# Inverse softmax sums of the quantised attentions: spread by fp32 selectors of 64 rows instead of three bf16 parts

## The chip, the core and the metric

The kernel runs on one core of one Trainium2 chip. The metric is the device time of one execution in microseconds, the median of several runs; the profile is one execution of its own.

## The reference, cut to what matters

Four transformer layers follow one another on x (8 batches of 256 tokens, 128 features). The third layer (L2 in the reference) has two attentions with 16 heads of 8 features whose weights are fake-quantised: a self attention over 256 keys (a1) and a cross attention over 64 context keys (a2).

```python
sim = jnp.einsum('bhid,bhjd->bhij', _fq(q, dq, 128.0, 8), _fq(k, dk, 128.0, 8)) * SCALE
attn = jax.nn.softmax(sim, axis=-1)
out = jnp.einsum('bhij,bhjd->bhid', _fq(attn, dw, 0.0, 8), _fq(v, dv, 128.0, 8))

def _fq(x, delta, zp, n_bits):
    xi = _round_ste(x / delta) + zp
    xq = jnp.clip(xi, 0.0, 2.0 ** n_bits - 1.0)
    return (xq - zp) * delta
```

Each softmax weight is divided by its sum before it is rounded to one of 256 levels, so the inverse of each sum has to reach every key's row at nearly fp32 accuracy ahead of the rounding. In the other attentions the sum divides the output instead; they are not touched.

## The kernel before

The eight batches are worked in two groups of four ("quads", four lanes l each); each group goes through all stages of `other_layers` in turn. Data stand transposed: features or keys on the partitions, the 256 queries of a lane along a row. TensorE, VectorE and ScalarE each run the same list of stages (`Stages`) with their own methods, in program order, and meet at semaphores (`sig[...]`, one count per event and lane). PSUM is two ring buffers of two banks (RING[0], RING[1]), used in turn or, in the long quantised attention, one for scores and one for spreads, and four single banks (BANK[0] to BANK[3]; the last two together are WIDE).

`long_levels` (L170) is the self attention a1. It runs eight steps k (lane k // 2, half h = k % 2, eight heads each), as a pipeline of three: step k makes the scores (`block`, four a step, TensorE at L951 and L956, exponential by ScalarE at L1366), step k-1 gets its softmax sums (`half_den`, L1043), their inverse (`invert`) and its multiplication (`spread`), step k-2 is converted to bf16 (`convert`, ScalarE, L1377) and weighs the values (`outs`, L983). Between them stand the row scores of the next lane (`rows`, L896), whose maxima VectorE takes (L1654); all of these go to the one buffer WIDE. Five row scores fall in an even k, three in an odd k, and none in k = 6 and 7. An odd k also turns the maxima of the next lane (`turn`, transposes at L926, copy MT at L1678, after the small operations at L1667 and L1669).

`short_attention` with `short_levels` (L216) is the cross attention a2: scores, exponentials (L1341) and sums for the four lanes, then `fours`, eight groups (lane l, g = 0 and 1) of a spread (L1094), a multiplication by VectorE (L1732), a conversion by ScalarE (L1384) and the weighing of the values two groups later (`fours_out`); VectorE scales a lane's output by L1718.

The part that the change touches:

- ScalarE makes the inverse as exp(-ln(sum)): `inverse` (L1343) waits for "den", writes LV (L1346) and then RS (L1348), [128, 256] in fp32 for one step or lane.
- VectorE cuts RS into three bf16 parts: `split` (L1683). TOP is the cast of RS (L1688), LESS its rest (L1690), NEXT the cast of the rest (L1693), and SPLIT (L1695) holds by row the first, second or third part; rows 0 to 7 of each group of eight carry the same sum, so that three of them can hold the three parts. The four instructions wait for each other.
- TensorE multiplies SPLIT by constant selectors: `spread` (L1054) in a1 and `fours` (L1089) in a2. Each has four matmuls, 128 rows by 128 columns on 256 queries, bf16. A selector `pick[:, u]` has ones in the three rows 16 u to 16 u + 2, so the sum of the three parts of one head arrives on all 128 partitions; `pick_pair` does so for two heads, 64 partitions each. In a1 they go to RING[1].
- VectorE multiplies the exponentials by what stands in the ring and writes the levels as bytes: L1712 in a1 (128 by 2048), L1732 in a2 (128 by 1024).

`spread(a, k, 0)` comes after block 2 and `spread(a, k, 1)` after block 3 and `turn`; each waits until the L1712 before it has read RING[1] (event "quantised"). VectorE has its own order: for a step the maximum of the first row scores, `split`, the next maximum, and so on. In a2 the split of lane 3 stands on VectorE ahead of the first L1732.

The selectors are constants: `constants()` builds one fp32 and one bf16 table, which SyncE loads to CF and CB. On its queue CF (345 KB) stands ahead of the vectors, x (1024 KB) and the first weights (320 KB), and counts to `loaded_x`; CB (4896 columns, 1224 KB) and the narrow matrices NW (384 columns, 192 KB) stand behind them and count to `loaded_b`. TensorE waits for `loaded_x`, folds some biases with VectorE's help (L1134 to L1136, last L1784), waits for `loaded_b` and begins with L689.

Of the kernel before, what the change touches and what calls it, by code (L numbers as in the profile page):

```python
# [8 lines left out]
BF16 = mybir.dt.bfloat16  # L9
# [8 lines left out]
LANES = 4  # L18
# [290 lines left out]
def constants():  # L309
# [17 lines left out]
    for v in range(2):  # L327
# [5 lines left out]
    small = np.zeros((P, 6), np.float32)  # L333
    small[:, 0], small[:, 1], small[:, 2] = 1e-5, 1e-30, 1e-6
    small[:, 3], small[:, 4] = feature % 8 != 0, feature % 8 == 2
    f32 = np.concatenate([center, mean, heads16, key_scale, heads8, ones_self.reshape(P, -1), ones_half.reshape(P, -1),
                          ones_pair.reshape(P, -1), ones_wide, small], 1)
# [32 lines left out]
    for row in (0, 64):  # L370
# [3 lines left out]
                          ends_q.reshape(P, -1), ends_k.reshape(P, -1), pick.reshape(P, -1), pick_pair.reshape(P, -1)], 1)  # L374
# [4 lines left out]
                 ones_pair=64, ones_wide=32, small=6)  # L379
B16_PARTS = dict(eye=P, fill=P, minus=8 * P, minus_pair=4 * P, dist=2 * P, tops=2 * P,  # L380
                 ends_q=QT * (ROWS - BIAS_AT), ends_k=QT * 16 * (ROWS - BIAS_AT), pick=8 * P, pick_pair=8 * P)
# [14 lines left out]
scaled grown carried spun gained given normed summed stream read queries kread qb kb klb km vb vread vq rowmax maxhi maxparts mt o top split  # L396
# [3 lines left out]
def build(nc, xT, ctxT, probsT, mask, maskT, weights, narrow, vectors, steps, biases, cf, cb, outT):  # L400
    with ExitStack() as ctx:
# [53 lines left out]
        TOP = sb("TOP", [P, S], BF16)  # L455
        LESS = sb("LESS", [P, S])
        NEXT = sb("NEXT", [P, S], BF16)
        SPLIT = sb("SPLIT", [P, LANES, S], BF16)
# [53 lines left out]
        pick = c["pick"].rearrange("p (u k) -> p u k", u=8)  # L512
        pick_pair = c["pick_pair"].rearrange("p (u k) -> p u k", u=8)
# [101 lines left out]
        def _(pe):  # L615
# [566 lines left out]
        def _(act):  # L1182
# [160 lines left out]
            def inverse(l, den, k, log):  # L1343

                act.wait_ge(*sig["den"].next("act", l))
                fn(LV[:, k, :], den[:, S:2 * S], ACT.Ln).then_inc(*sig[log].one(l))  # L1346
                act.wait_ge(*sig[log].next("act", l))
                fn(RS[:, k, :], LV[:, k, :], ACT.Exp, scale=-1.0).then_inc(*sig["inverse"].one(l))  # L1348

            def sums(a, l):  # L1350
                inverse(l, BANK[l], l, "den_read" if a.quant else "den_log")
# [17 lines left out]
            def invert(a, k):  # L1369
                inverse(k // 2, BANK[0], k % 4, "den_read")  # L1370
# [47 lines left out]
        def _(dve):  # L1418
# [264 lines left out]
            def split(l, k):  # L1683


                dve.wait_ge(*sig["inverse"].next("dve", l))
                whole = RS[:, k, :]
                v.tensor_copy(TOP[:, :], whole).then_inc(*sig["top"].one(l))  # L1688
                dve.wait_ge(*sig["top"].last())
                v.scalar_tensor_tensor(out=LESS[:, :], in0=TOP[:, :], scalar=f["small"][:, 3:4], in1=whole,  # L1690
                                       op0=ALU.mult, op1=ALU.subtract).then_inc(*sig["top"].one(l))
                dve.wait_ge(*sig["top"].last())
                v.tensor_copy(NEXT[:, :], LESS[:, :]).then_inc(*sig["top"].one(l))  # L1693
                dve.wait_ge(*sig["top"].last())
                v.scalar_tensor_tensor(out=SPLIT[:, k, :], in0=NEXT[:, :], scalar=f["small"][:, 4:5], in1=LESS[:, :],  # L1695
                                       op0=ALU.mult, op1=ALU.subtract).then_inc(*sig["split"].one(l))

            def sums(a, l):
                if a.quant:
                    split(l, l)  # L1700
# [4 lines left out]
            def invert(a, k):  # L1705
                split(k // 2, k % 4)
# [45 lines left out]
            e = Stages(base, context, rows, turn, cols, sums, nothing, parts, nothing, nothing, values, self_keys, nothing, nothing, invert, nothing,  # L1752
# [162 lines left out]
```

## Time and profile before

| | |
|---|---|
| median of 3 runs | 1231.11 us (1229.7 to 1251.04) |
| the profiled execution, its own time | 1231.94 us |
| its span | 1230.2 us |
| TensorE busy | 972.4 us (79%), 8426 matmul records |
| VectorE busy | 605.5 us (49%) |
| ScalarE busy | 579.9 us (47%) |
| TensorE's granted clock over the span, 1 is the full one | 0.886 |
| the long quantised attention a1, first and second quad | 361 to 472 us, 836 to 947 us |
| the steps of a2's `fours`, first quad | 515 to 529 us |

Times are in microseconds from the start of the span. Matmuls are pipelined and a record reaches to the end of its results, so records overlap: what one costs TensorE is the distance to the start of the next, not its duration. A fp32 matmul leaves two records. "64*128" is the tile of the array, here 64 rows by 128 columns. A line in brackets behind a row tells how long the engine had been idle and who released it.

### The profile page before, as it was taken

What the parts mean: (1) busy time and instruction counts of PE and PEld (TensorE: products, weight loads), DVE (VectorE), ACT (ScalarE), POOL (GpSimd) and SP (SyncE); (2) the same over time, 40 slices, a digit from 0 to 9 for tenths busy, and PEclk for the clock granted to TensorE, in tenths of its full rate; (3) what the DMA queues carried; (4) which work ended last, traced back from release to release, by engine and by line L of the source; (5) the groups of instructions that cost most, each with busy time, mean ns of one, the idle gap of its engine ahead of it and who ended that gap; (6) DMA issues with size and microseconds to landing.
All of it is one profiled execution on the core that took longest, in us unless ns stands there. A gap on an engine that the chain in (4) does not pass through costs nothing.

```text
span 1230.2 us, 19578 instructions
## 1 busy us (share of the span) xinstructions
PE 972.4 (79%) x8426; PEld 585.6 (48%) x8426; DVE 605.5 (49%) x1025; ACT 579.9 (47%) x1097; POOL 9.6 (1%) x16
## 2 busy tenths in 40 slices
PE   4989999999846765688689799946666669769897
PEld 3565455544522323266556465532233248546556
DVE  2352400105387775745740625376875763870423
ACT  2314233331644684455556252463666464547354
POOL 3000000000000000000000000000000000000000
PEclk9878999998868797798799998976987789789999
DMA  7200000000000000000000000000000000000000
GB/s 210 66 1 1 1 1 1 1 1 1 1 0 1 1 1 0 1 1 1 1 2 2 2 1 18 2 1 1 1 1 1 1 1 1 1 2 3 1 2 17
DMA packets 13444, 10.74 MB, mean 9 GB/s; under 512 B 11120, under 2 KB 12272, under 8 KB 12848
## 3 DMA queue, kind: packets, MB, share of 16 engines
q1 hardware_dynamic: 13360, 9.51, 2.7%
q8 instruction: 67, 1.10, 0.4%
q14 instruction: 17, 0.14, 0.0%
HBM read 8.46 MB, written 1.05 MB: 8 GB/s over the span
## 4 chain that ended last, share of the span: by engine, by line
PE 58%; DVE 28%; ACT 11%; issue 1%; DMA 1%; SPq 0%; DVEq 0%; ACTq 0%
DVE MX L1654 11%; PE BANKS L983 10%; PE BANKS L1173 7%; PE RING L1159 4%; PE RING L951 4%; PE RING L1110 4%; DVE R L1712 3%; PE RING L896 2%; PE BANKS L673 2%; PE RING L680 2%; PE BANKS L1124 2%; PE BANKS L1043 2%; PE RING L840 2%; ACT R L1366 2%; PE BANKS L675 2%; PE RING L956 1%
## 5 line engine op out<-in xcount | busy, mean ns | idle before, releaser
L1341 ACT ACTIVATE R<-RING 128x1024 f32<-128x1024 f32 (+1 forms) x112 | 104.5, 961 | 190.0 <-PE RING L956 162.9
L1654 DVE TENSOR_REDUCE MX<-RING 128x4 f32<-128x1024 f32 (+2 forms) x144 | 162.0, 1159 | 30.5 <-PE RING L840 16.0
L951 PE MATMUL RING<-Q,R 64*128 64x256 bf16 (+1 forms) x640 | 102.4, 368 | 23.1 <-ACT R L1366 19.2
L1366 ACT ACTIVATE R<-RING,QSC 128x1024 f32<-128x1024 f32 x64 | 71.1, 1111 | 85.0 <-PE RING L956 84.5
L896 PE MATMUL RING<-R,Q 64*128 64x512 f32 (+2 forms) x256 | 69.1, 620 | 50.2 <-DVE MX L1654 37.1
L1703 DVE TENSOR_TENSOR ON<-BANKS,RS 128x256 f32<-128x256 f32 x32 | 13.6, 425 | 186.5 <-ACT RS L1348 186.5
L1173 PE MATMUL BANKS<-CB 128*128 128x512 bf16 x250 | 97.4, 390 | 0.0
L983 PE MATMUL BANKS<-R 128*32 128x256 f32 (+1 forms) x1152 | 85.7, 379 | 13.7 <-ACT R L1384 6.5
L1411 ACT ACTIVATE HALVES<-RING 64x8 f32<-64x8 f32 x255 | 43.7, 171 | 98.9 <-PE RING L1159 98.9
L951 PEld LDWEIGHTS RING<-Q,R 64*128 64x128 bf16 (+1 forms) x640 | 42.3, 147 | 79.3 <-ACT R L1366 35.5
L1712 DVE TENSOR_TENSOR R<-R,RING 128x2048 uint8<-128x2048 f32 x32 | 73.1, 2284 | 13.1 <-PE RING L1060 12.7
L1159 PEld LDWEIGHTS RING<-HALVES,NW 64*64 64x64 f32 x510 | 47.9, 131 | 59.7 <-ACT HALVES L1411 58.8
L956 PE MATMUL RING<-MT,CB 64*128 64x256 bf16 x480 | 71.3, 303 | 0.0
L1159 PE MATMUL RING<-HALVES,NW 64*64 64x8 f32 x510 | 70.9, 210 | 0.0
L1654 DVE TENSOR_REDUCE MX<-BANKS 128x4 f32<-128x1024 f32 x48 | 58.6, 1221 | 19.7 <-PE BANKS L896 19.7
L840 PE MATMUL RING<-CB,SL 64*128 64x128 bf16 x1024 | 67.7, 229 | 0.0
L1110 PE MATMUL RING<-HN,W 128*128 128x256 f32 x256 | 60.5, 382 | 6.4 <-DVE HN L1439 5.5
L1377 ACT ACTIVATE R<-R 128x2048 bf16<-128x2048 uint8 x32 | 60.5, 1901 | 7.3 <-PE BANKS L983 7.3
L983 PE MATMUL BANKS<-R,CF 128*32 128x256 f32 x832 | 63.3, 380 | 0.0
L896 PEld LDWEIGHTS RING<-R,Q 64*128 64x128 f32 (+1 forms) x256 | 21.9, 190 | 80.4 <-issue 30.2
L1110 PEld LDWEIGHTS RING<-HN,W 128*128 128x128 f32 x256 | 48.0, 190 | 15.7 <-DVE HN L1439 7.2
L840 PEld LDWEIGHTS RING<-CB,SL 64*128 64x128 bf16 x1024 | 53.1, 100 | 4.7
(232 smaller groups left out, 1580.2 us busy)
## 6 DMA issues: line engine op xcount, KB each, us to landing
W<-in_weights SPq DMA_DIRECT2D x1, 1920.0 KB, 7.3
CB<-in_cb SPq DMA_DIRECT2D x1, 1224.0 KB, 8.6
XS<-in_xT SPq DMA_DIRECT2D x1, 1024.0 KB, 5.6
R<-in_maskT SPq DMA_DIRECT2D x2, 512.0 KB, 7.9
out<-XS SPq DMA_DIRECT2D x8, 128.0 KB, 2.0
W<-in_weights SPq DMA_DIRECT2D x1, 768.0 KB, 9.4
CX<-in_ctxT SPq DMA_DIRECT2D x2, 256.0 KB, 3.9
R<-in_mask SPq DMA_DIRECT2D x1, 512.0 KB, 5.3
```

What stands on the lines that cost most here:

```text
L840: last = mm(dst[:, t * P:(t + 1) * P], slope(h, v), dist[64 * (h % 2):64 * (h % 2) + 64, v], start=False, stop=(v == 1))
L896: last = mm(dst, q[side, t * P:(t + 1) * P], km[side, g * 512:g * 512 + n], start=True, stop=not a.mask)
L951: mm(dst, keys, q[side], start=True, stop=False)
L956: last = mm(dst, less, MT[side, l, :], start=False, stop=True)
L983: last = mm(dst[32 * j:32 * j + 32, at:at + S], wt, src_of(u, t), start=not written[l, j], stop=left[l, kind, j] == 0, skip_group_check=True)
L1110: last = mm(r[:, half * 512 + t * S:half * 512 + t * S + S], W[:, at:at + P], HN[:, l, :], start=True, stop=True)
L1159: mm(RING[t // 128][0:NS, (t % 128) * B:(t % 128) * B + B], at, H[:, t - 1, :], start=False, stop=(t % 64 == 63), skip_group_check=True).t ...
L1173: mm(BANK[1][:, :], c["eye"], CB[:, 0:512], start=True, stop=True)
L1341: fn(to, of, ACT.Exp, scale=scale_of(a, a.groups[gi])).then_inc(*sig["exp"].one(l))
L1366: fn(PT_HALF[:, k % 2, g * 1024:(g + 1) * 1024], RING[0][:, :], ACT.Exp, scale=scale_of(a, a.groups[0])).then_inc(*sig["exp"].one(l))
L1654: v.tensor_reduce(dst, src, AX.X, ALU.max).then_inc(*sig["rowmax"].one(l))
L1712: v.tensor_tensor(to.rearrange("p (u t q) -> p u t q", u=4, t=QT), PT_HALF[:, k % 2, ch * 2048:(ch + 1) * 2048].rearrange("p (u t q) -> p ...
```

## The change

The three parts go. `split`, its buffers TOP, LESS, NEXT and SPLIT and the events "top" and "split" are deleted; VectorE does nothing between RS and its next multiplication. TensorE reads RS itself, in fp32, once the new event "inverted" says that ScalarE has written it. The selectors are fp32, with a one in a single row, and each uses only 64 rows (partitions 0 to 63 or 64 to 127); a spread is still four matmuls of 256 queries, now in the order lower half, upper half, lower half, upper half, each half writing its own PSUM bank. Their places in the ring stay the same. The selectors move from the bf16 table (which loses 2048 columns of 2 bytes) to the fp32 table (which gains 1021 columns of 4 bytes on 128 rows).

```diff
+    pick = np.zeros((P, 4, P), np.float32)
+    pick_pair = np.zeros((P, 4, P), np.float32)
+    for at in (0, 64):
+        for u in range(4):
+            pick[at + 16 * u, u] = 1.0
+            pick_pair[at + 16 * u, u, :64] = 1.0
+            pick_pair[at + 16 * u + 8, u, 64:] = 1.0
...
-    pick = np.zeros((P, 8, P), np.float32)
-    pick_pair = np.zeros((P, 8, P), np.float32)
-    for u in range(8):
-        at = 16 * u
-        pick[at:at + 3, u] = 1.0
-        pick_pair[at:at + 3, u, :64] = 1.0
-        pick_pair[at + 8:at + 11, u, 64:] = 1.0
...
+            def spread_pairs(r, picks, sums, k):
+
+                for i in range(2):
+                    for b in range(2):
+                        side, u = slice(64 * b, 64 * b + 64), sums[2 * b + i] % 4
+                        last = mm(r[:, 512 * b + i * S:512 * b + i * S + S], picks[side, u, :], RS[side, k, :], start=True, stop=True)
+                return last
+
             def spread(a, k, ch):
                 l, h = divmod(k, 2)
                 if ch == 0:
-                    pe.wait_ge(*sig["split"].next("pe", l))
-                r = ring("quantised", l, 1)
-                for i in range(4):
-                    last = mm(r[:, i * S:i * S + S], pick[:, 2 * i + ch, :], SPLIT[:, k % 4, :], start=True, stop=True)
-                last.then_inc(*sig["spread"].one(l))
+                    pe.wait_ge(*sig["inverted"].next("pe", l))
+                spread_pairs(ring("quantised", l, 1), pick, [2 * i + ch for i in range(4)], k % 4).then_inc(*sig["spread"].one(l))
...
             def fours(a, l):
-                pe.wait_ge(*sig["split"].next("pe", l))
+                pe.wait_ge(*sig["inverted"].next("pe", l))
                 for g in range(2):
-                    r = ring("quantised", l)
-                    for i, u in enumerate(a.units[4 * g:4 * g + 4]):
-                        last = mm(r[:, i * S:i * S + S], pick_pair[:, u, :], SPLIT[:, l, :], start=True, stop=True)
-                    last.then_inc(*sig["spread"].one(l))
+                    spread_pairs(ring("quantised", l), pick_pair, a.units[4 * g:4 * g + 4], l).then_inc(*sig["spread"].one(l))
...
-                fn(RS[:, k, :], LV[:, k, :], ACT.Exp, scale=-1.0).then_inc(*sig["inverse"].one(l))
+                fn(RS[:, k, :], LV[:, k, :], ACT.Exp, scale=-1.0).then_inc(*sig[done].one(l))
...
-            def split(l, k):
-
-
-                dve.wait_ge(*sig["inverse"].next("dve", l))
-                whole = RS[:, k, :]
-                v.tensor_copy(TOP[:, :], whole).then_inc(*sig["top"].one(l))
-                dve.wait_ge(*sig["top"].last())
-                v.scalar_tensor_tensor(out=LESS[:, :], in0=TOP[:, :], scalar=f["small"][:, 3:4], in1=whole,
-                                       op0=ALU.mult, op1=ALU.subtract).then_inc(*sig["top"].one(l))
-                dve.wait_ge(*sig["top"].last())
-                v.tensor_copy(NEXT[:, :], LESS[:, :]).then_inc(*sig["top"].one(l))
-                dve.wait_ge(*sig["top"].last())
-                v.scalar_tensor_tensor(out=SPLIT[:, k, :], in0=NEXT[:, :], scalar=f["small"][:, 4:5], in1=LESS[:, :],
-                                       op0=ALU.mult, op1=ALU.subtract).then_inc(*sig["split"].one(l))
```

## Rows read from the trace of the kernel before

**Rows 1.** The page, the chain that ended last, by engine.

```profile
PE 58%; DVE 28%; ACT 11%; issue 1%; DMA 1%; SPq 0%; DVEq 0%; ACTq 0%
```

**Rows 2.** Busy time by window (us, with records), then clock, DMA share, GB/s.

```profile
361.00:472.00 111.00, 71.88 (x759) 30.86 (x758) 80.00 (x85) 69.30 (x64) 0.00 (x0) 0.79 0.00 1
```

**Rows 3.** The chain that ended last, in pieces: start, us, what.

```profile
377.75 0.48 DVE SPLIT L1695
...
546.16 1.73 PE RING L1110 x8
...
991.51 0.48 DVE SPLIT L1695
```

**Rows 4.** Groups by line and shape: busy us, mean ns, idle before.

```profile
L1110 PEld LDWEIGHTS RING<-HN,W 128*128 128x128 f32 x256 | 48.0, 190 | 15.7 <-DVE HN L1439 7.2 <-issue 2.3
...
L1690 DVE SCALAR_TENSOR_TENSOR LESS<-TOP,CF,RS 128x256 f32<-128x256 bf16 x24 | 11.6, 484 | 0.8
...
L1693 DVE CAST NEXT<-LESS 128x256 bf16<-128x256 f32 x24 | 7.0, 293 | 0.8
```

**Rows 5.** Timeline of TensorE in a fp32 attention: start, us, engine, line.

```profile
703.03 0.60 PE L951 MATMUL RING<-Q,R 64*128 64x256 f32 x4
703.47 0.28 PE L956 MATMUL RING<-MT,CB 64*128 64x256 bf16 x2
```

**Rows 6.** Timeline of the long quantised attention, 378 to 395 us.

```profile
378.09 0.27 PE L956 MATMUL RING<-MT,CB 64*128 64x256 bf16 x2
...
379.29 2.28 DVE L1712 TENSOR_TENSOR R<-R,RING 128x2048 uint8<-128x2048 f32 x1
...
383.32 0.60 PE L1060 MATMUL RING<-SPLIT,CB 128*128 128x256 bf16 x4
...
383.96 2.29 DVE L1712 TENSOR_TENSOR R<-R,RING 128x2048 uint8<-128x2048 f32 x1
...
387.53 0.39 PE L896 MATMUL BANKS<-R,Q 64*128 64x512 bf16 x2 [1.16 <-DVE MX L1654]
...
388.87 1.22 DVE L1654 TENSOR_REDUCE MX<-BANKS 128x4 f32<-128x1024 f32 x1
...
390.00 2.28 DVE L1712 TENSOR_TENSOR R<-R,RING 128x2048 uint8<-128x2048 f32 x1
...
393.53 0.61 PE L1060 MATMUL RING<-SPLIT,CB 128*128 128x256 bf16 x4
...
394.07 0.39 PE L896 MATMUL BANKS<-R,Q 64*128 64x512 bf16 x2
```

**Rows 7.** The chain in pieces, end of the long attention.

```profile
461.85 0.50 DVE SPLIT L1695
...
462.39 1.05 PE RING L1060 x4
...
463.46 2.30 DVE R L1712
```

**Rows 8.** Timeline of the short quantised attention, 514 to 522 us.

```profile
514.82 1.05 PE L1094 MATMUL RING<-SPLIT,CB 128*128 128x256 bf16 x8
...
517.40 3.48 DVE L1732 TENSOR_TENSOR R<-R,RING 128x1024 uint8<-128x1024 f32 x3
518.65 3.32 ACT L1384 ACTIVATE R<-R 128x1024 bf16<-128x1024 uint8 x3 [2.86 <-DVE R L1732]
...
521.26 1.22 DVE L1732 TENSOR_TENSOR R<-R,RING 128x1024 uint8<-128x1024 f32 x1 [0.38 <-PE RING L1094]
```

**Rows 9.** Timeline of the start.

```profile
11.96 1.87 PE L1134 MATMUL BANKS<-VEC,W 128*128 128x1 f32 x8 [11.96 <-DMA W<-in_weights]
...
15.56 0.15 DVE L1784 COPY MEANS<-DER 128x1 f32<-128x1 f32 x1
```

**Rows 10.** The chain in pieces, start of the span.

```profile
5.09 11.09 DMA NW<-in_narrow
...
16.32 1.19 PE RING L689 x2
```

More of the change, by code:

```diff
@@ L332, in constants @@
     ones_wide[64:, 16:] = 1.0
-    small = np.zeros((P, 6), np.float32)
+    pick = np.zeros((P, 4, P), np.float32)
[5 more added lines that the diff above has]
+            pick_pair[at + 16 * u + 8, u, 64:] = 1.0
+    small = np.zeros((P, 3), np.float32)
     small[:, 0], small[:, 1], small[:, 2] = 1e-5, 1e-30, 1e-6
-    small[:, 3], small[:, 4] = feature % 8 != 0, feature % 8 == 2
     f32 = np.concatenate([center, mean, heads16, key_scale, heads8, ones_self.reshape(P, -1), ones_half.reshape(P, -1),
-                          ones_pair.reshape(P, -1), ones_wide, small], 1)
+                          ones_pair.reshape(P, -1), ones_wide, small, pick.reshape(P, -1), pick_pair.reshape(P, -1)], 1)
     minus = np.zeros((P, 8, P), np.float32)
@@ L373, in constants @@
                           dist.reshape(P, -1), tops.reshape(P, -1),
-                          ends_q.reshape(P, -1), ends_k.reshape(P, -1), pick.reshape(P, -1), pick_pair.reshape(P, -1)], 1)
+                          ends_q.reshape(P, -1), ends_k.reshape(P, -1)], 1)
     return np.ascontiguousarray(f32), np.ascontiguousarray(b16)
 F32_PARTS = dict(center=P, mean=P, heads16=8, key_scale=P, heads8=4, ones_self=128, ones_half=64,
-                 ones_pair=64, ones_wide=32, small=6)
+                 ones_pair=64, ones_wide=32, small=3, pick=4 * P, pick_pair=4 * P)
 B16_PARTS = dict(eye=P, fill=P, minus=8 * P, minus_pair=4 * P, dist=2 * P, tops=2 * P,
-                 ends_q=QT * (ROWS - BIAS_AT), ends_k=QT * 16 * (ROWS - BIAS_AT), pick=8 * P, pick_pair=8 * P)
+                 ends_q=QT * (ROWS - BIAS_AT), ends_k=QT * 16 * (ROWS - BIAS_AT))
 W_AT = {n: i * D for i, n in enumerate(SQUARE)}
@@ L395 @@
 square square1 logvar dev rstd exp den_read den_log inverse levels gate kmb packed packed_q repacked staged high mid kq
-scaled grown carried spun gained given normed summed stream read queries kread qb kb klb km vb vread vq rowmax maxhi maxparts mt o top split
+scaled grown carried spun gained given normed summed stream read queries kread qb kb klb km vb vread vq rowmax maxhi maxparts mt o inverted
 quantised gated rest rest_k part u result derived taken""".split()
@@ L454, in build @@
         MT = sb("MT", [P, LANES, S], BF16)
[L455 to L458, printed above, removed]
         R1, R2, R3 = (sb(f"R{i}", [P, 8192]) for i in (1, 2, 3))
@@ L511, in build @@
         minus_pair = c["minus_pair"].rearrange("p (h k) -> p h k", h=4)
-        pick = c["pick"].rearrange("p (u k) -> p u k", u=8)
-        pick_pair = c["pick_pair"].rearrange("p (u k) -> p u k", u=8)
+        pick = f["pick"].rearrange("p (u k) -> p u k", u=4)
+        pick_pair = f["pick_pair"].rearrange("p (u k) -> p u k", u=4)
         ends_q = c["ends_q"].rearrange("p (t o c) -> p t o c", t=QT, o=1).broadcast_to([P, QT, 16, ROWS - BIAS_AT])
@@ L1341, in cols, with inverse @@
                     fn(to, of, ACT.Exp, scale=scale_of(a, a.groups[gi])).then_inc(*sig["exp"].one(l))
-            def inverse(l, den, k, log):
+            def inverse(l, den, k, log, done):
                 act.wait_ge(*sig["den"].next("act", l))
@@ L1347, in inverse @@
                 act.wait_ge(*sig[log].next("act", l))
-                fn(RS[:, k, :], LV[:, k, :], ACT.Exp, scale=-1.0).then_inc(*sig["inverse"].one(l))
+                fn(RS[:, k, :], LV[:, k, :], ACT.Exp, scale=-1.0).then_inc(*sig[done].one(l))
             def sums(a, l):
-                inverse(l, BANK[l], l, "den_read" if a.quant else "den_log")
+                inverse(l, BANK[l], l, *(("den_read", "inverted") if a.quant else ("den_log", "inverse")))
             def self_keys(l):
@@ L1369, in invert @@
             def invert(a, k):
-                inverse(k // 2, BANK[0], k % 4, "den_read")
+                inverse(k // 2, BANK[0], k % 4, "den_read", "inverted")
             def convert(a, k, ch):
@@ L1750, in inner @@
                 last.then_inc(*sig["gated"].one(l))
-            e = Stages(base, context, rows, turn, cols, sums, nothing, parts, nothing, nothing, values, self_keys, nothing, nothing, invert, nothing,
+            e = Stages(base, context, rows, turn, cols, sums, nothing, parts, nothing, nothing, values, self_keys, nothing, nothing, nothing, nothing,
                        spread, outs, fours, fours_end, inner, nothing, nothing,
```

3 lines of the change are left out of this document (removed).

## The prediction

> **What bounds the kernel now.** I read the chain that ended last first. TensorE holds 58% of it, VectorE 28%, ScalarE 11% [rows 1]: no engine is the bound for the whole run, the stages hand the end to one another, so only the places that the change touches count. I then looked up which stretches those are. The split of the inverse (four VectorE instructions) runs 24 times, 8 in each of the two long quantised attentions (361 to 472 us and 836 to 947 us) and 4 in each short one; the spread (four matmuls) runs 32 times in the long ones, 16 in the short ones. In the first long stretch of 111 us TensorE is busy 71.9 us, VectorE 80.0, ScalarE 69.3, at a granted clock of 0.79 [rows 2]. None is full. The timeline shows why: each engine takes its work in program order, the row-score banks and the two halves of the ring are held once each, and the engines wait for each other in turn. What a shorter split is worth must be walked through, not read from a busy share. Followed through the four stretches, the chain holds 13 of the 24 splits (6, 5, 1 and 1 in the four stretches) (the first and the last of the 13 in [rows 3]) and 14 of the 48 spreads. Both are on it often enough to matter.
>
> **What goes.** A split is 0.29 + 0.48 + 0.29 + 0.48 us [rows 4] (the casts at L1688 and L1693 have one duration, so have L1690 and L1695), with three hand-overs about 1.66 us from the end of RS to the end of SPLIT. Times 24 that is 40 us of VectorE. If all 13 on the chain came out whole, 13 x 1.66 = 21.6 us. That is the lower bound of this term; the upper is 0, where something else is ready no earlier.
>
> The wait itself only moves: TensorE waited for SPLIT, now for RS, and behind it stand the same spread, row scores and sums. RS is held until the spreads have read it; its next writer, four steps of ScalarE later, comes long after, so nothing new waits there.
>
> **What comes.** A spread before is four bf16 matmuls with 256 columns, one record each: from the start of one to the next work on TensorE 0.54 us (393.53 to 394.07 in [rows 6]), of which 4 x 0.107 = 0.43 is columns (at the full clock, 2.4 GHz) and 0.11 a gap. After, it is four fp32 matmuls of 64 rows. The trace has this shape: L951 in the fp32 attentions, on two row tiles in turn. One pair is four records (two passes each), and it takes 0.44 us from its start to the next work, 703.03 to 703.47 [rows 5]; the same pair one after the other would be 4 x 0.216 = 0.86 us, by eight fp32 records of L1110 in 1.73 us [rows 3]. So the two row tiles run side by side, and a spread becomes two pairs, 0.87 us: **+0.43 us** each at the full clock, +0.86 at the half one. On TensorE alone 48 x 0.43 = 21 us are added. The end of it comes later by the same 0.43; from the start of a spread to the multiply that reads it is 0.64 us now (383.32 to 383.96 in [rows 6]), so 1.07 after.
>
> A small part comes back. The gap of 0.11 us stands where the kind of tile changes: 128-row spread, then 64-row scores. After the change the first spread of a k has 64-row work before it and, with rows left, behind it, so the gaps on those sides go. The second spread of an odd k comes after full transposes (turn), and there a gap of 0.11 is new in front. The Trainium skill, page "TensorEngine Tiling (Array Packing)", section "Key Properties", says that changing the tiling mode, not just the tile, drains the engine; the trace agrees by its 0.11 us. Without it the spread would cost 0.43 us in all places instead of 0.2 to 0.54, which is under 2 us in the sum.
>
> **The long attention, walked.** The unit is one step k of eight. TensorE: block 0, row scores, the sums of k-1, block 1, row scores, block 2, spread(k-1, first), row scores, sums, block 3, (turn), spread(k-1, second), row scores, outs. VectorE: a row maximum, the split, a maximum, the 2.29 us multiply L1712, a maximum, (MP, MT), L1712.
>
> Odd k, first spread (378 us in [rows 6]): block 2 waits for an exponential of ScalarE and its last pair ends at 378.09 + 0.11 = 378.20; the split ended at 377.75 + 0.48 = 378.23. So the split is hidden within 0.1 us by block 2. New start 378.20, multiply at 378.20 + 1.07 = 379.27, against 379.29, when a row maximum, pushed back by the split, let it go. Change 0: the 1.66 us is eaten by block 2 and by the longer matmuls. Second spread: 383.32 + 0.11 (gap) + 0.05, multiply at + 0.43 more: **+0.6 us**, and nothing covers it.
>
> Even k, entered 0.6 late (388 us in [rows 6]): the split is on the chain (the row maximum behind it starts at 388.87). Without it that maximum is limited by its row scores, which need the bank that the maximum before it frees: the row maximum before ends 0.6 later, at 388.0, the scores take 0.1 + 0.43 (they start at 387.53 when the bank is freed at 387.39), so it starts at 388.5 and ends at 389.7. Block 2 starts at 388.3, its four pairs of 0.11 end at 388.74, spread 388.74, multiply 389.8 against 390.00: **-0.2** with the 0.6 already in it. The second spread: before, TensorE came to it at the half clock at 393.53; by the same order it is between -0.9 (if the clock is full then) and +0.3 (in a k whose block 2 was held by ScalarE). I take -0.2, the value of the step before it.
>
> So a pair of steps gives -0.2, two pairs -0.4, k = 5 gives +0.6, and k = 6 and 7 have no row scores and go by ScalarE, whose exponentials and conversions fill a step of 9 us; they carry the +0.2. At k = 8 nothing but the chain is left [rows 7]: RS, split, spread, multiply, spread, outs. It starts 1.68 earlier (1.66 and a hand-over). At the half clock, as now (a spread to its multiply 462.39 to 463.46, 1.07 us), both spreads cost 0.86 more: 0.0. At the full clock the two spreads cost nothing more than now: -1.7. TensorE's wait ahead of it shrinks, so I take the middle, -0.8. Long attention: **-0.6 us** each, bounds -10 (six splits of the chain, whole) and +14 (every one of 16 spreads 0.86 late, half clock).
>
> **The short attention.** Here TensorE's spreads of lane 0 are done early, at 514.82 + 0.64 [rows 8], but the first multiply L1732 starts at 517.40, because VectorE's queue has the last lane's split ahead of it. Now nothing is ahead: 514.82 + 1.07 = 515.9, **-1.5 us**. After that the multiplies (1.22 us each and 0.48 us of scaling for every second) run nearly back to back; the one wait of 0.38 (521.26) arose at the half clock. The loop multiply 1.22, conversion 1.1, outs 0.3, spread 1.07, with hand-overs 3.8 us for three multiplies, is 1.27 us each; VectorE's own work is about 1.33 (the first three multiplies take 3.48, three conversions 3.32 [rows 8], and every second one is followed by 0.48 of scaling, partly overlapped). So VectorE still sets it: I take **-1.6 us** each. If TensorE were at the half clock, outs and spread double, the loop is 5.0 us for three, 1.67 each, and seven of them take back 2.4: bound +0.8; the other bound is -1.9, with the wait of 0.38 gone too.
>
> **The start.** The selectors move from the bf16 table to the fp32 one: 1021 columns of 4 bytes on 128 rows, 510 KB, are loaded ahead of x and the first weights, and 512 KB fewer behind them. The first weights land at 11.96 us, the bf16 table and NW (1224 + 192 KB by their shapes) at 5.09 + 11.09 = 16.18, so 336 KB a us [rows 9, 10]; the first group lands 1.5 us later, 13.5. The small chain from there to the end of L1784 lasts 11.96 to 15.71 and would end at 17.2; TensorE starts now at 16.3 with the second group. **+1.0 us**, bounds 0 and +1.5.
>
> **Sum**, on the profiled execution (span 1230.2, its own time 1231.94): 2 x (-0.6) + 2 x (-1.6) + 1.0 = -3.4, so 1228.5; that execution lies 0.8 above the median of 1231.11, so about **1228 us**.
>
> **Rivals.** (A) *The splits come out whole*: 13 on the chain, -21.6, plus 1: 1231 - 20.6 = 1210. For it: the chain names them and they are most visible in even k. Against: in the odd k block 2 ends within 0.04 us of the split, and every gain ends in a spread that is 0.43 longer. 6%; half of it, about 1220, a further 12%.
> (B) *TensorE becomes the bound* (slower): the second spreads and the short attention's loop run at the half clock, where a spread costs 0.86 more. Place: 8 second spreads of a long attention, and the 1.67 us loop of the short. 2 x (8 x 0.86 + 2.4 - 1.5 - 0.8) + 1 = +15: 1246. It decides once TensorE's clock in these stretches stays at the half level for most spreads; now it is 0.79 on average [rows 2], which is the full level in 58% of the time, and with the spreads longer and the waits ahead of them shorter TensorE idles less; that speaks against it. 9%.
> (C) *The fp32 weight loads are not hidden.* Loads of 128 fp32 columns last 0.19 us [rows 4]; if a tile's next load waited for its matmul, a pass would be 0.19 + 0.216 = 0.41 and a spread 1.62 instead of 0.87. The 0.75 falls on 32 multiplies of the long attentions and about 2 us on each short one: +28, 1256. Against it L1110, whose eight passes of 0.216 leave no room for eight loads of 0.19 [rows 3]. 4%. The Trainium skill, "TensorE: Matmul & The Clock Gate", section "The mechanism", says that weight loads overlap a running matmul only where the row group differs, which is this rival, and in the same section names a background buffer as a second way; the rows of L1110, all on one row group, contradict the first.
>
> **How the numbers follow.** My forecast, a gain of a few us that the longer spreads mostly eat: 69%. The range holds it with its own spread of about 7 us, the half-way case of A, and part of B: 1215 to 1240. The measurement of this kernel tells about 2% (25 us) from no change. Faster by that means under 1206.5: 1%. Slower by that means above 1255.7: C's upper half and an unlucky B, 3%. Within: 96%.
>
> **What would show it.** Right: pairs of fp32 spread matmuls at 0.43 to 0.44 us; the second multiply of an odd k about 1.1 us after its spread's start; L1732 starting some 1.1 us behind the first spread of the short attention, the stretch shorter by 1.5 us; L689 starting at about 17.3 us; VectorE's busy time down by 37 us and the span by 3. Wrong: a long attention shorter by over 3 us (then the split, not block 2 and the spread, was what ended last), or spreads of 1.6 us, or a granted clock under 0.75 there.

## The result, and the profile after

| | before | after |
|---|---|---|
| median beside each other, 13 runs each | 1229.46 us | 1223.88 us |
| ratio of the two, 95% interval | | 0.9948 (0.9929 to 0.9966) |
| the profiled execution, its own time | 1231.94 us | 1243.79 us |
| its span | 1230.2 us | 1241.9 us |

The forecast was 1228 us (1215 to 1240), a gain of 3 us; the measured ratio is a gain of about 6 us. The kernel after, run once more as it stands, came out at 0.9977 (0.9953 to 1.0002), so the gain is somewhere between 3 and 6 us. The profiled execution of after is the longer one because the recurrence ahead of the changed stages, which no edit touches, took 159.12 us in it at a granted clock of 0.82 and 137.74 us at 1.00 in the one of before, and each profile of this study has about one of these two lengths there, whatever the kernel, so that stages are compared below and not spans.

The page of the kernel after: busy time by engine, the chain by engine, and two groups (busy us, mean ns | idle before, who ended it); the last line is the group of the multiply in the kernel before.

```profile
PE 1002.6 (81%) x8618; PEld 608.1 (49%) x8618; DVE 570.9 (46%) x929; ACT 579.4 (47%) x1097; POOL 9.6 (1%) x16
...
PE 61%; DVE 25%; ACT 11%; issue 1%; DMA 1%; SPq 0%; DVEq 0%; ACTq 0%
...
L1689 DVE TENSOR_TENSOR R<-R,RING 128x2048 uint8<-128x2048 f32 x32 | 73.2, 2288 | 42.6 <-PE RING L1053 42.1
...
L1053 PE MATMUL RING<-RS,CF 64*128 64x256 f32 x384 | 55.7, 412 | 11.6 <-DVE R L1689 8.4
...
L1712 DVE TENSOR_TENSOR R<-R,RING 128x2048 uint8<-128x2048 f32 x32 | 73.1, 2284 | 13.1 <-PE RING L1060 12.7
```

VectorE is busy 34.6 us less (605.5 before), nearly the 37 us that the removed instructions last by [rows 4]. TensorE is busy 30 us more, but 21.4 of these are the longer recurrence, in which it is busy throughout: a second profile of the kernel before, with a recurrence of 159.05 us, has 991.4 us of TensorE, so the change adds about 11. The share of the chain moved from VectorE to TensorE [rows 1]; one of TensorE's three points is the recurrence too (59% and 28% in that second profile). VectorE's multiply in the long attention (L1689, L1712 before) idles 42.6 us ahead of it in place of 13.1, and nearly all of that, 42.1 and 12.7 us, is ended by the spread: VectorE now waits for TensorE in the time in which it had made the split.

Stages by windows: the long attention of the first quad (first exponential to the first matmul of the projection behind it), the short attention, and the stretch behind it up to the wide fp32 layer (L1106, L1110 before). Columns as in [rows 2]: length, busy TensorE, weight loads, VectorE, ScalarE, GpSimd, then clock. Before:

```profile
362.49:472.18 109.69, 70.95 (x750) 30.28 (x748) 79.71 (x84) 69.30 (x64) 0.00 (x0) 0.80 0.00 1
472.18:529.15 56.97, 36.91 (x270) 19.49 (x266) 39.74 (x69) 28.36 (x44) 0.00 (x0) 0.79 0.00 1
529.15:539.40 10.25, 8.86 (x36) 7.17 (x33) 2.96 (x7) 4.18 (x12) 0.00 (x0) 0.83 0.00 1
```

After:

```profile
381.12:490.83 109.71, 75.68 (x814) 36.87 (x812) 68.37 (x52) 68.98 (x64) 0.00 (x0) 0.84 0.00 1
490.83:546.16 55.33, 39.04 (x302) 22.06 (x298) 33.78 (x53) 28.37 (x44) 0.00 (x0) 0.82 0.00 1
546.16:554.73 8.57, 7.18 (x37) 6.00 (x33) 2.96 (x7) 4.19 (x12) 0.00 (x0) 1.00 0.00 1
```

Three readings. The long attention of this quad did not move, though VectorE lost 11 us of work in it. The short one is 1.6 us shorter. And 1.7 us come from a stretch that the change does not touch: the same instructions at a granted clock of 1.00 in place of 0.83.

How a step of the long attention looks now (timeline of after; start, us, engine, line). The first spread of an odd k, and the second one of the same k behind `turn`:

```profile
395.24 0.27 PE L950 MATMUL RING<-MT,CB 64*128 64x256 bf16 x2
...
395.35 1.03 PE L1053 MATMUL RING<-RS,CF 64*128 64x256 f32 x8
...
396.22 0.38 PE L890 MATMUL BANKS<-R,Q 64*128 64x512 bf16 x2
396.43 2.29 DVE L1689 TENSOR_TENSOR R<-R,RING 128x2048 uint8<-128x2048 f32 x1 [1.46 <-PE RING L1053]
...
400.10 0.19 DVE L1665 TENSOR_TENSOR MP<-MX,MP 128x32 bf16<-128x32 f32 x1
...
400.35 0.28 PE L920 MATMUL BANKS<-CB,MP 128*128 128x128 bf16 x2 [2.21 <-DVE MP L1665]
400.56 1.53 PE L1053 MATMUL RING<-RS,CF 64*128 64x256 f32 x8
...
401.88 0.43 PE L945 MATMUL RING<-Q,R 64*128 64x256 bf16 x2
...
402.14 2.29 DVE L1689 TENSOR_TENSOR R<-R,RING 128x2048 uint8<-128x2048 f32 x1 [1.17 <-PE RING L1053]
```

The first spread takes 395.35 to 396.22, 0.87 us, with no gap on either side, and its multiply starts 1.08 after it (0.87 and 1.07 were forecast). The second takes 1.32 us, 400.56 to 401.88: the granted clock fell to its half level at 401.17, and the multiply starts 1.58 after it. In the six odd steps with a `turn` this distance is 1.18 to 2.13 us, where 1.1 was forecast; the shortest ones ran at the full clock. Ahead of the second spread the two transposes L920 take 0.21 us to the next start, of which 2 x 0.053 are columns at the full clock: 0.10 is a gap where the tiles change from 128 rows to 64. The Trainium skill, "TensorEngine Tiling (Array Packing)", section "Key Properties", lets a change of the tiling mode drain the array and a change of the tile alone not; the gap of 0.10 behind L920 and none between L950 (64 rows) and L1053 agree with it. More to the point is who TensorE waited for: 2.21 us in front of the transposes, for VectorE's small operation L1665. The spread that stands behind them in the program needs of VectorE only that the multiply before it has read the ring, which it had done at 396.43 + 2.29 = 398.72, and waits with them.

The short attention in after: the first two spreads, the first multiplies, and the loop.

```profile
533.15 2.00 PE L1053 MATMUL RING<-RS,CF 64*128 64x256 f32 x16
...
534.34 2.35 DVE L1709 TENSOR_TENSOR R<-R,RING 128x1024 uint8<-128x1024 f32 x2 [12.75 <-PE RING L1053]
...
537.01 1.14 PE L1053 MATMUL RING<-RS,CF 64*128 64x256 f32 x8
...
538.30 1.13 PE L1053 MATMUL RING<-RS,CF 64*128 64x256 f32 x8
```

The first multiply starts 1.19 us behind the start of the first spread; before it was 2.58 us, 514.82 to 517.40 [rows 8]. The two spreads shown next follow each other at 1.29 us, and the eight multiplies at 1.32 us on average, the pace of VectorE, as forecast (1.27 by the loop, 1.33 by VectorE's own work).

The start: the first weights land, the small chain ends, TensorE's first layer begins.

```profile
11.96 1.86 PE L1130 MATMUL BANKS<-VEC,W 128*128 128x1 f32 x8 [11.96 <-DMA W<-in_weights]
...
15.55 0.15 DVE L1761 COPY MEANS<-DER 128x1 f32<-128x1 f32 x1
15.76 1.22 PE L683 MATMUL RING<-CX,CF 128*128 128x256 f32 x2 [0.50 <-DVE MEANS L1761]
```

By this one profile the start became 0.56 us shorter (16.32 before, [rows 10]), where +1.0 was forecast. Whether a single profile can be read to half a microsecond is a question that the kernel before answers below.

### The profile page after: what moved, and what is told of

The parts are those of the page before. It is cut to its first block, busy times and chain, and to the rows that moved or that the text cites. A ratio compares the mean times of both kernels' runs of the same rounds, so it can differ in the third digit from the quotient of the medians.

```text
span 1241.9 us, 19866 instructions
## 1 busy us (share of the span) xinstructions
PE 1002.6 (81%) x8618; PEld 608.1 (49%) x8618; DVE 570.9 (46%) x929; ACT 579.4 (47%) x1097; POOL 9.6 (1%) x16
## 4 chain that ended last, share of the span: by engine, by line
PE 61%; DVE 25%; ACT 11%; issue 1%; DMA 1%; SPq 0%; DVEq 0%; ACTq 0%
DVE MX L1650 10%; PE BANKS L977 9%; PE BANKS L1169 8%; PE RING L1155 5%; PE RING L945 5%; PE RING L1106 4%; DVE R L1689 3%; PE RING L1053 3%; ACT R L1362 3%; PE RING L890 2%; PE BANKS L667 2%; PE BANKS L1120 2%; PE RING L674 2%; PE RING L834 2%; PE BANKS L1037 2%; PE RING L950 2%
## 5 line engine op out<-in xcount | busy, mean ns | idle before, releaser
L1169 PE MATMUL BANKS<-CB 128*128 128x512 bf16 x250 | 112.5, 450 | 0.0
L1689 DVE TENSOR_TENSOR R<-R,RING 128x2048 uint8<-128x2048 f32 x32 | 73.2, 2288 | 42.6 <-PE RING L1053 42.1
L1155 PEld LDWEIGHTS RING<-HALVES,NW 64*64 64x64 f32 x510 | 54.6, 150 | 73.4 <-ACT HALVES L1407 72.5
L945 PEld LDWEIGHTS RING<-Q,R 64*128 64x128 bf16 (+1 forms) x640 | 42.1, 146 | 79.8 <-ACT R L1362 38.3
L1155 PE MATMUL RING<-HALVES,NW 64*64 64x8 f32 x510 | 78.0, 224 | 0.0
L950 PE MATMUL RING<-MT,CB 64*128 64x256 bf16 x480 | 69.7, 298 | 0.0
L1106 PE MATMUL RING<-HN,W 128*128 128x256 f32 x256 | 60.5, 382 | 6.4 <-DVE HN L1435 5.6
L1053 PE MATMUL RING<-RS,CF 64*128 64x256 f32 x384 | 55.7, 412 | 11.6 <-DVE R L1689 8.4
```

Source lines behind the costliest of these rows:

```text
L945: mm(dst, keys, q[side], start=True, stop=False)
L950: last = mm(dst, less, MT[side, l, :], start=False, stop=True)
L1106: last = mm(r[:, half * 512 + t * S:half * 512 + t * S + S], W[:, at:at + P], HN[:, l, :], start=True, stop=True)
L1155: mm(RING[t // 128][0:NS, (t % 128) * B:(t % 128) * B + B], at, H[:, t - 1, :], start=False, stop=(t % 64 == 63), skip_group_check=True).t ...
L1169: mm(BANK[1][:, :], c["eye"], CB[:, 0:512], start=True, stop=True)
L1689: v.tensor_tensor(to.rearrange("p (u t q) -> p u t q", u=4, t=QT), PT_HALF[:, k % 2, ch * 2048:(ch + 1) * 2048].rearrange("p (u t q) -> p ...
```

## The experiments

Every run was timed against the kernel before on the same chip. All lengths of stages below are of its one profile, both quads: the long attention, the short one, and the stretch behind.

**The kernel before and the kernel after once more**, with no edit.

> The kernel before once more, so that two profiles of one program can be laid side by side. If the stages that the change does not touch differ between profiles only by the level of TensorE's clock (one stage of 310 us was 2.4 us shorter in the profile of the changed kernel), then this profile differs from the first one of before by 1 to 3 us in such stages and by up to 1.5 us in the long quantised attention, with a ratio of 1.000 in time. If those stages really became shorter by the change, this profile repeats each of them within 0.3 us.

> The changed kernel once more. Walk of the prediction: 3.4 us below before (0.997), long attention -0.6 us each, short -1.6 each, start -0.5 as its first profile showed. Rival: the 5 to 6 us of the first timing are real and lie in the long attentions (-1.5 us and more each).

The kernel before against itself gave 1.0030 (0.9998 to 1.0062), so differences of 0.3% are near what this measurement can tell; the kernel after gave 0.9977 (0.9953 to 1.0002). The more useful yield is a second sample of each stage. The kernel before, the two long attentions of this second profile:

```profile
378.56:483.70 105.14, 65.02 (x750) 28.50 (x748) 79.61 (x84) 68.80 (x64) 0.00 (x0) 0.86 0.00 1
852.00:961.87 109.87, 71.30 (x750) 30.35 (x749) 79.69 (x84) 69.26 (x64) 0.00 (x0) 0.80 0.00 1
```

One program, the same 79.6 us of VectorE and 69 us of ScalarE, and 4.7 us between the two quads. What differs is TensorE: 65.0 us busy at a clock of 0.86 and 71.3 us at 0.80. So a difference of a few us in this stage in one pair of profiles says nothing about an edit, and from here on I use means: 107.6 us over six long attentions with the split and bf16 selectors (105.1 to 109.9), 108.4 us over six with neither (106.4 to 111.7). The difference is +0.8 us, with each mean uncertain by about 1 us.

**Only the long attentions changed; only the short ones changed.** Each keeps `split` and the bf16 selectors for the other attention. The edits are shown against the kernel after, without the lines of the ring and the event. Only long, in `fours`, which waits for "split" again:

```diff
-                    spread_pairs(ring("quantised", l), pick_pair, a.units[4 * g:4 * g + 4], l).then_inc(*sig["spread"].one(l))
+                    for i, u in enumerate(a.units[4 * g:4 * g + 4]):
+                        last = mm(r[:, i * S:i * S + S], pick_pair[:, u, :], SPLIT[:, l, :], start=True, stop=True)
```

Only short, in `spread`, which waits for "split" too:

```diff
-                spread_pairs(ring("quantised", l, 1), pick, [2 * i + ch for i in range(4)], k % 4).then_inc(*sig["spread"].one(l))
+                for i in range(4):
+                    last = mm(r[:, i * S:i * S + S], pick[:, 2 * i + ch, :], SPLIT[:, k % 4, :], start=True, stop=True)
```

> Only the long quantised attentions changed, the short ones keep their split. Walk: -1.2 us for both long ones and -0.5 at the start, ratio 0.998 to 0.999. Rival (the splits on the chain come out whole in the long attentions): -5 us or more, ratio below 0.996.

> Only the short quantised attentions changed. Walk: first multiply 1.5 us earlier against the last RS, stage -1.6 us each, -3.2 us in all, ratio 0.997. Rival (the longer spreads take it back at TensorE's half clock): stage within 0.5 us of before, ratio 1.000.

Only long: 1.0014 (1.0001 to 1.0027). Only short: 0.9946 (0.9927 to 0.9966), the ratio of the whole change. The long attentions give nothing; the short ones give all of it. Short attention: 56.6 and 57.4 us with the bf16 selectors, 55.9 and 55.6 with the fp32 ones. The stretch behind it: 10.25 and 11.03 with the bf16, 8.56 and 8.56 with the fp32. These two, 2 x (1.4 + 1.7) = 6.2 us, are the 0.54% of this run (6.6 us). The first of the two is the change's own: from the start of the first spread to the end of the short attention it takes 14.1 to 14.3 us in each of eight quads with the split and bf16 selectors, and 13.0 to 13.1 in each of twelve with neither. It is not the clock: a kernel below that keeps the split takes 14.4 us there at a granted clock of 1.00.

**Why the long attention does not move: one term at a time.** Either the split changes nothing there and the longer spread nothing either, or both are large and cancel. Two kernels set one of them alone, in both kinds of attention. The first has the fp32 spread and keeps the split, and makes the spread wait for it though it reads RS (here the line of the long one):

```diff
-                    pe.wait_ge(*sig["inverted"].next("pe", l))
+                    pe.wait_ge(*sig["split"].next("pe", l))
                 spread_pairs(ring("quantised", l, 1), pick, [2 * i + ch for i in range(4)], k % 4).then_inc(*sig["spread"].one(l))
```

The second has the bf16 spread and a split of one instruction. It leaves out the second and third part of the inverse, so the inverse that arrives has bf16 accuracy only:

```diff
             def split(l, k):
                 dve.wait_ge(*sig["inverse"].next("dve", l))
-                whole = RS[:, k, :]
-                v.tensor_copy(TOP[:, :], whole).then_inc(*sig["top"].one(l))
...
-                v.scalar_tensor_tensor(out=SPLIT[:, k, :], in0=NEXT[:, :], scalar=f["small"][:, 4:5], in1=LESS[:, :],
-                                       op0=ALU.mult, op1=ALU.subtract).then_inc(*sig["split"].one(l))
+                v.tensor_scalar(SPLIT[:, k, :], RS[:, k, :], f["small"][:, 4:5], None, ALU.mult).then_inc(*sig["split"].one(l))
```

> The fp32 spreads of 64 rows as in the changed kernel, but VectorE still makes the split and TensorE waits for it, although nothing reads it: the price of the longer spread alone. Walk: long attention +5 to +7 us each (each of 16 multiplies 0.43 later, less where something else is later), short one +0.5. About the short attention two theories: (busy) the full clock after it comes from TensorE's longer spreads, then the stage behind it is 8.6 us here too; (gap) it comes from the idle time ahead of the second lane's spread being gone, then it is 10.25 us here, as before.

> bf16 spreads as before, but the split is one VectorE instruction that keeps only the first of the three parts (the lower two are left out): what the split is worth alone. Walk: long attention -2 to -5 us each; short one -1 us, as the first multiply comes 1.3 us earlier. Rival (block 2 ends as late as the split everywhere): long attention within 0.5 us. In the stage behind the short one, (busy) gives 10.25 us, (gap) gives 8.6 us.

| long attention, us | bf16 spread | fp32 spread | the spread's price |
|---|---|---|---|
| split of four instructions | 107.6 (mean of 6) | 110.8, 112.5 | +4.1 |
| one instruction; none | 99.6, 101.7 | 108.4 (mean of 6) | +7.7 |
| the split's worth | -6.9 | -3.2 | |

Ratios: 1.0051 (1.0037 to 1.0065) for the first kernel and 0.9866 (0.9838 to 0.9894) for the second, 6.3 us more and 16.5 less; the stages of their profiles and the start add up to 7 more and 16 less. So both terms are large, and larger than was expected of the split (-2 to -5), a little smaller for the spread (+5 to +7). The short split takes 0.35 us where the four instructions with their hand-overs took 1.66; of the 1.3 us saved, 8 times, 6.9 of 10.5 come out. With hardly a split in the way, the longer spread costs 7.7 us, 0.48 for each of 16, its whole 0.43 of TensorE's time and no cover; behind the full split it costs 4.1. The two are not independent: -6.9 and then +7.7, or +4.1 and then -3.2, leave +0.8.

The split's worth is not TensorE's wait for it. In the kernel before TensorE idles until SPLIT ahead of 5 of its 16 first spreads, 7.2 us in both attentions, and the shorter split gives 2 x 6.9. The other way is VectorE's own order, in which a row maximum stands behind the split and the multiply behind that. The chain of the kernel before goes on so behind the split at 377.75 [rows 3]:

```profile
378.24 1.14 DVE MX L1654
379.37 2.19 DVE R L1712
```

It goes on from the split to a row maximum in 9 of its 11 splits in the long attentions, in 8 of them straight on to the multiply, and to the spread only in the last step of each.

In the stretch behind the short attention these two kernels tell the two theories of the expectations apart. It took 8.56 us with the longer spread and the split, and 11.2 and 10.1 with the bf16 spread and the short split, so a missing wait ahead of a spread is not what shortens it. The longer spreads are needed, but they are not enough: two kernels below have them in the short attention and take 10.0 to 10.1 us.

**Selectors of 128 rows in the long attention**, which lengthens a spread by another 0.86 us: each fp32 matmul takes the full array, so the four come one after another.

```diff
-                spread_pairs(ring("quantised", l, 1), pick, [2 * i + ch for i in range(4)], k % 4).then_inc(*sig["spread"].one(l))
+                r = ring("quantised", l, 1)
+                for i in range(4):
+                    last = mm(r[:, i * S:i * S + S], pick[:, 2 * i + ch, :], RS[:, k % 4, :], start=True, stop=True)
+                last.then_inc(*sig["spread"].one(l))
```

> As the changed kernel, but in the long attentions each fp32 selector has all 128 rows, so that the four matmuls of a spread go one after the other: 4 x 0.43 = 1.73 us instead of 0.87. If spreads are on the path as the walk says, each of 16 multiplies comes 0.87 later less 1 us of waits: +8 to +12 us for each long attention. If they are hidden, under +3.

Ratio 1.0187 (1.0169 to 1.0206); long attentions 120.6 and 122.2 us. Timeline of this kernel:

```profile
372.31 1.99 PE L1063 MATMUL RING<-RS,CF 128*128 128x256 f32 x8
...
374.35 2.29 DVE L1693 TENSOR_TENSOR R<-R,RING 128x2048 uint8<-128x2048 f32 x1 [2.50 <-PE RING L1063]
```

From spread to multiply it is 2.04 us in place of 1.08: the two row tiles do run side by side. Against the kernel after that is +0.96 a spread, 16 of them 15 us, and 13.0 come out, where 8 to 12 were expected. So the spreads stand on the path nearly throughout.

**Moved spreads.** If the spread's length is what counts, then the place of its start counts as much. It now needs only ScalarE's RS and the ring that the multiply before it has read, but TensorE reaches it behind block 2, which waits for an exponential, and behind `turn`, which waits for VectorE. First move: the first spread ahead of block 2, in the list of stages, for all engines.

```diff
-        if live:
-            e.block(a, k, 2)
         if last:
             e.spread(a, k - 1, 0)
         if live:
+            e.block(a, k, 2)
+        if live:
             e.rows(a, l, rest[2:3])
```

Second move, on top: the second spread ahead of `turn` on TensorE; VectorE's multiply stays behind `turn`.

```diff
+        if last:
+            e.spread(a, k - 1, 1, 0)
+        if live:
             if h and l < LANES:
                 e.turn(a, l)
         if last:
-            e.spread(a, k - 1, 1)
+            e.spread(a, k - 1, 1, 1)
```

The last of the four arguments says which half: 0 the matmuls of TensorE, 1 the multiply of VectorE. The third kernel has both moves on the kernel before.

> As the changed kernel, but in a step of the long attention the first spread is issued ahead of block 2 instead of behind it, in the 1.1 us in which TensorE waits for ScalarE's exponential. Walk: the first multiply of each step 0.4 to 1.0 us earlier, long attention -3 to -5 us each, ratio to before 0.990. Rival (block 2 and its exponential are then late, since RS is ready only just ahead of it): no gain or a loss of 1 us.

> The changed kernel with both spreads of a step moved on TensorE: the first ahead of block 2, the second ahead of the transposes of turn (VectorE keeps its order). In the first profile of the changed kernel the second multiply of an odd k starts 1.6 us after its spread begins behind turn, and the next block waits behind that spread. Walk: beyond the kernel with the first move alone another -1.2 us in k = 1, 3 and 5, -3 us for each long attention, 96 to 98 us, ratio to before 0.983. Rival (block 0 of the next step is bound elsewhere): under -1 us beyond the first move.

> The kernel before (bf16 parts, split on VectorE) with the same two moves. The first move can give nothing, since the split ends as late as block 2 does, and can hold block 2 back by 0.5 us; the second gives 1 us in each odd k. Walk: long attention 104 to 106 us, ratio 0.996. If the two moves gave as much here as in the changed kernel, the gain of the order would not need the change: ratio 0.985.

| | ratio (95%) | long attentions, us |
|---|---|---|
| first move on the kernel after | 0.9875 (0.9848 to 0.9903) | 100.2, 102.1 |
| both moves on the kernel after | 0.9814 (0.9771 to 0.9856) | 96.1, 97.9 |
| both moves on the kernel before | 1.0000 (0.9989 to 1.0011) | 107.0, 106.4 |

Timeline with both moves, the second spread of an odd k:

```profile
379.68 1.13 PE L1056 MATMUL RING<-RS,CF 64*128 64x256 f32 x8
380.80 0.18 DVE L1668 CAST MP<-MX 128x32 bf16<-128x32 f32 x1
381.01 0.19 DVE L1670 TENSOR_TENSOR MP<-MX,MP 128x32 bf16<-128x32 f32 x1
381.26 0.29 PE L923 MATMUL BANKS<-CB,MP 128*128 128x128 bf16 x2 [0.45 <-DVE MP L1670]
381.59 0.29 DVE L1679 COPY MT<-BANKS 128x256 bf16<-128x256 bf16 x1 [0.38 <-PE BANKS L923]
381.80 2.28 DVE L1696 TENSOR_TENSOR R<-R,RING 128x2048 uint8<-128x2048 f32 x1
```

The spread fills what was TensorE's wait for VectorE: the multiply L1696 starts right behind the copy, with nothing in brackets, where in after it had idled 1.17 us. TensorE's wait ahead of the transposes is 0.45 us in place of 2.21. The move saves 7 us in each long attention, the two together 11. On the kernel before they save nothing measurable. There the spread waits for the split, an operation of VectorE, and what it is issued earlier is waited out at the split. The profiles show it, in the spread's group for the kernel before and then for the same with both moves:

```profile
L1060 PE MATMUL RING<-SPLIT,CB 128*128 128x256 bf16 x128 | 22.4, 305 | 13.7 <-DVE SPLIT L1695 7.2 <-DVE R L1712 6.2
...
L1065 PE MATMUL RING<-SPLIT,CB 128*128 128x256 bf16 x128 | 21.5, 295 | 33.6 <-DVE SPLIT L1700 27.4 <-DVE R L1719 6.2
```

With the moves TensorE idles until SPLIT ahead of all 16 first spreads, 27.4 us; in the kernel after with both moves its wait for RS there is 2.7 us. The combination, median 1205.92 us beside 1230 for the kernel before, beats both kernels, and it leaves nothing of the computation out. So the change is worth some 23 us (18 to 28 by the interval) once the order fits it, and 3 to 6 without.

## Why the prediction was right or wrong

The time, 1223.88 us, lies in the range, 4 us under the forecast, and within 2% of before. But its parts did not all hold.

- *The spread's size*: right. 0.87 us at the full clock and 1.08 us to the multiply (forecast 0.87, 1.07), no gap on its 64-row sides. Rival C (weight loads not hidden, a spread of 1.62) falls: 384 loads, mean 194 ns by their group, and four passes of each row tile in 0.87 us. The loads of a pair, 0.19 us each, run inside the 0.216 us in which the pair before it streams on the same rows of the array, and the 128-row spreads took 2.04 us to the multiply with eight loads of 0.20, so the loads are hidden there too. The rule that the prediction cited beside it, the Trainium skill, "TensorE: Matmul & The Clock Gate", section "The mechanism", lets a load overlap a running matmul where the row group differs; neither trace agrees with that as the only way, and the second way of that section, a background buffer, would allow both.
- *The long attention*: the sum was near (-0.6 forecast, +0.8 measured, each with 1 us of doubt), the two terms in it were not. The step that failed is "So the split is hidden within 0.1 us by block 2 [...] Change 0" and its like for even k, where the walk gave the split and the longer spread a net of a few tenths each. Measured against the kernel before, a shorter split alone gives 6.9 us of the stage and the longer spread alone costs 4.1, and 7.7 once the split is short. That block 2 ended as late as the split hid it from TensorE only; the row maximum and the multiply behind it in VectorE's order were moved by it. That the sum still came out near 0 is in part luck. The walk had both on the path but followed one pair of steps in one profile, and another profile of the same kernel has this stage 4.7 us shorter. Its bounds, -10 and +14, held all that the runs gave (-6.9 for the split alone, +13.8 for the spread of 128 rows against before).
- *The condition named as wrong* ("a long attention shorter by over 3 us") did not come for the change, but it did come with half of it, the kernel with a split of one instruction. What it was to show, that the split and not block 2 ended last, is true of VectorE's order, by the chain and by that kernel, and of TensorE in 5 of 16 steps.
- *The short attention*: right, in place and nearly in size. -1.6 forecast, -1.4 measured (57.0 us, mean of six of the kernel before, its repetition and only long; 55.6, mean of six of the kernel after, its repetition and only short), of which 1.3 lie behind the first spread. The first move and the 128-row spreads left this attention's code as it is, and there it took 56.9 to 57.2 us: the 1.3 behind the first spread came there too, and 1.3 more went ahead of it, so only the part behind the first spread is sure; the first multiply starts 1.19 us behind it (forecast 1.07). The kernel that keeps the split and only has longer spreads needs 14.4 us from the first spread on, in place of 14.3: the longer spread costs the loop next to nothing, VectorE sets it, as the walk said.
- *Behind the short attention*: missed. The prediction looked for the price of the clock inside the changed stages only. The stretch behind went from 10.25 us to 8.56 us in both quads, 3.4 us in all, more than the changed short attention itself gives.
- *The start*: too much. First layer at 16.32, 14.00, 14.59 and 14.20 us with the old tables (mean 14.8), 15.76, 15.05, 15.02, 15.69 and 15.61 with the new ones (mean 15.4): +0.6 where +1.0 was forecast, within its bounds. The first weights land at 10.6 us on average with the old tables and at 11.6 with the new ones, 1.0 later where 1.5 was forecast; in the two profiles shown they land at the same 11.96. The kernel with selectors of 128 rows, with another 256 KB ahead of the weights, starts at 16.95.
- *Rival A* (13 splits whole, 1210) falls as a net, though much of it, 2 x 6.9 us for the shortened split, is there and is eaten by the longer spread. *Rival B* (TensorE the bound at the half clock) falls in the short attention, where the clock was 1.00 in the loop; in the long one it is there in part, as the second spread at 400.56 shows (1.32 us in place of 0.87).

The sum with what was measured: 2 x (+0.8 - 1.4 - 1.7) + 0.6 = -4.0 us, between the two measured ratios (-6.4 and -2.8 us).

## What to carry to other kernels

When an operation is moved off one engine and grows on another, price both terms on their own, and each with the other in place, even where they nearly cancel: the one that remains is the next thing to cover. Taking away a wait changes what an instruction depends on, and the order written for the old dependence is then wrong; ask of each instruction that lost a wait where it could now be issued, above all inside a wait of its engine for the engine that it no longer needs. And don't walk a schedule to tenths of a microsecond in one profile before a second profile of the same kernel has shown how far the stage moves by itself.

## What was not expected of the hardware

- The same program's long attention took 105.1 to 109.9 us, at granted clocks of 0.86 and 0.80; where in the stage TensorE's clock stands at its half level is not the same in each execution, nor in the two quads of one.
- The stretch behind the short attention, fp32 matmuls of one shape and order in every kernel, took 8.56 us (clock 1.00) in both quads of the kernel after, of its repetition, of the one with only the short attentions changed, of the one with the longer spread and the split, and of the one with both moves. With the first move alone and with 128-row selectors it took 10.0 to 10.1 us (clock 0.85), though their short attention has the same code. With bf16 spreads it was 10.1 to 11.2. TensorE's busy time in the 8 us ahead does not tell them apart (5.85 of 7.88 us ahead of the slower one with the first move, 5.84 of 7.88 in after). What sets the moment of the fall stays open; that the stretch runs in part at the half level where it is longer is shown, by 0.83 and 1.00 in the windows above. So some 3.4 of the 3 to 6 us that the change gives were not earned by shorter work, and another edit elsewhere can take them back, as the first move did.
- The first weights landed between 9.97 and 11.96 us over four profiles with the same tables, so a change of the start under 1 us needs several profiles.
